# Silu and residual ahead of a state-space loop, shifted tiles written by the arithmetic itself, and a last sum put together early

**Profiler page.** How to read it: one execution, slowest core, us unless ns; L and a number is a source line. 1 busy time by engine, 2 the same in 40 slices (tenths; PEclk the granted TensorE clock), 3 DMA queues, 4 the chain that set the end, 5 groups by cost and what they waited for, 6 DMA issues and landing times. The chain is left out here.

```text
span 519.7 us, 7173 instructions; the slowest of 8 cores (507.6 to 519.7 us)
## 1 busy us (share of the span) xinstructions
PE 410.5 (79%) x2128; PEld 254.8 (49%) x2128; DVE 422.7 (81%) x788; ACT 346.8 (67%) x594; POOL 344.4 (66%) x267
## 2 busy tenths in 40 slices
PE   7998328777777777777777777788998988998985
PEld 4744314444444444444444444446456866556863
DVE  1747869999999999999999999955687756577843
ACT  2139238888888888888888888961555833535831
POOL 2140399999999999999999999841542423442320
PEclk9699659999999999999999999997997999997999
DMA  7701853333333333333333332001430000030000
GB/s 202 197 2 22 252 202 123 122 122 122 121 122 122 122 124 126 124 127 122 121 132 123 122 127 93 2 0 35 189 81 1 1 1 1 1 82 0 1 1 23
DMA packets 16025, 46.97 MB, mean 90 GB/s; under 512 B 2290, under 2 KB 5028, under 8 KB 15604
## 3 DMA queue, kind: packets, MB, share of 16 engines
q1 hardware_dynamic: 15524, 46.11, 26.6%
q0 software_dynamic: 176, 0.33, 0.4%
q10 hardware_dynamic: 288, 0.08, 0.1%
HBM read 44.11 MB, written 0.57 MB: 86 GB/s over the span
## 5 line engine op out<-in xcount | busy, mean ns | idle before, releaser
L1420 POOL TENSOR_TENSOR arena<-arena 128x836 f32<-128x836 f32 x128 | 248.0, 1959 | 28.8 <-DVE arena L1117 27.8
L1160 DVE TENSOR_TENSOR_SCAN arena<-ps,arena 128x580 f32<-128x580 f32 x128 | 181.9, 1421 | 2.4
L846 ACT ACTIVATE ps<-arena 128x1024 f32<-128x1024 f32 x128 | 143.3, 1119 | 49.0 <-DVE arena L1160 37.7
L550 PE MATMUL ps<-ident,arena 128*128 128x128 f32 x512 | 82.3, 284 | 77.4 <-DVE arena L1160 61.5
L557 PE MATMUL ps<-arena,ident 128*128 128x512 f32 x256 | 132.1, 599 | 0.7 <-ACT arena L856 0.7
L550 PEld LDWEIGHTS ps<-ident,arena 128*128 128x128 f32 x512 | 54.9, 143 | 139.8 <-DVE arena L1160 113.2
L856 ACT ACTIVATE arena<-ps,arena 128x256 f32<-128x256 f32 x256 | 105.1, 460 | 1.3 <-PE ps L550 1.2
L1151 DVE SCALAR_TENSOR_TENSOR arena<-ps,arena 128x444 f32<-128x444 f32 x128 | 76.1, 595 | 0.6 <-DVE arena L1143 0.6
L1471 POOL TENSOR_TENSOR arena<-arena 128x512 f32<-128x512 f32 x18 | 18.7, 1041 | 40.0 <-DVE arena L1287 40.0
L557 PEld LDWEIGHTS ps<-arena,ident 128*128 128x128 f32 x256 | 39.2, 193 | 1.4 <-ACT arena L856 1.4
L1143 DVE TENSOR_TENSOR arena<-ps,arena 128x376 f32<-128x376 f32 x64 | 34.8, 545 | 6.0 <-DMA arena<-b_rows 5.9
(11 more groups left out here) (198 smaller groups left out, 572.8 us busy)
## 6 DMA issues: line engine op xcount, KB each, us to landing
arena<-b_rows SPq DMA_DIRECT2D x64, 512.0 KB, 3.6
arena<-c_rows SPq DMA_DIRECT2D x1, 2176.0 KB, 14.7
arena<-arena SPq DMA_DIRECT2D x4, 512.0 KB, 5.6
first_weights<-in_k_tables SPq DMA_DIRECT2D x1, 1280.0 KB
arena<-in_k_tables SPq DMA_DIRECT2D x1, 1280.0 KB
first_weights<-in_ffn_wqkv SPq DMA_DIRECT2D x1, 768.0 KB
arena<-in_ffn_wqkv SPq DMA_DIRECT2D x1, 768.0 KB
xT<-in_x SPq DMA_DIRECT2D x2, 256.0 KB, 5.0
```

Of the source, the lines that this page charges most:

```text
L550: mm = pe.transpose(bank[:, b * DI + m * P:b * DI + (m + 1) * P], hst[G % STATES][:, m, tokens], ident[:])
L846: act.activation(decay(m), steps[:, m, :], ACT.Exp, scale=A[:, m, G:G + 1]).then_inc(s["da_ok"], 1)
L1160: dve.tensor_tensor_scan(hst[G % STATES][:, m, :], decay(m)[:, WARM:], dBu[G % 3][:, m, WARM:], start[:, G % 2, m:m + 1], ALU.mult, ALU.ad ...
L1420: pool.tensor_tensor(dBu[G % 3][:, m, EARLY:], du[:, m, EARLY:], B_row[G % ROWS_B][:, EARLY:], ALU.mult)\
```

**Old kernel.**

- time, median of 3 runs: 520.02 us (519.54 to 522.65)
- profiled execution: time, span of its slowest core: 523.76 us, 519.7 us
- spans of the 8 cores: 507.6 to 519.7 us
- VectorE busy: 422.7 us (81%)
- TensorE busy (matmul): 410.5 us (79%)
- ScalarE busy: 346.8 us (67%)
- GpSimd busy: 344.4 us (66%)

**Task.**

```python
h = layernorm(x) * (1 + ca) + sa
# mamba(h): residual = h
xi, z = split(layernorm(h) @ W_in)
u = silu(conv(xi)); B, C, delta = projections of u
for t: state = state * exp(delta * A) + (delta * u) * B;  y = state . C
mamba = h + ((y + u * D) * silu(z)) @ W_out
x = x + ga * mamba(h)

h = layernorm(x) * (1 + cb) + sb
for each of 2 layers:                       # ffn(h)
    s = shift_token(h)      # second half of the features one token later
    h = h + local_attention(rotary(l2norm(s @ wq, s @ wk)), s @ wv) @ wo
    s = layernorm(shift_token(h))
    a, g = split(s @ w1 + b1)
    h = h + (a * gelu(g)) @ w2 + b2
x = x + gb * ffn(h)
```

**Patch.**

- The silu of z is taken by ScalarE where z was copied out of PSUM ahead of the loop (with a table load there); the table load and the two silu after the loop go.
- GpSimd multiplies `hres` by the gate and adds it to `xT` ahead of the loop; the four matmuls of the residual after the loop go.
- `shifted` writes `hs` and `fs` by the operation that makes the values (norm scaling, sum with PSUM), once for each half of the partitions; the full-width `hf` is written after them. In the block norm the product with the flag (`at["flag"]`) for the first 64 tokens is folded into scale and shift (`early_mod`), so those columns take an operation of their own.
- In the last layer `(hf + b2) * gate` and its sum with `xT` are made around the norm's scaling, and after the last projection one operation is left.
- Some waits are added or renamed to suit.

```diff
@@ tensor
-            for ch in range(NC2):
-                pe.matmul(ps[:, 4 + ch, 0:LW], ident[:], chunk(hres, ch, LW, WARM), start=True, stop=False)
+            pe.wait_ge(s["h_ok"], HALVES * NS)
...
                     mm = pe.matmul(ps[:, 4 + ch, 0:LW], w_out[:, m, :], chunk(zs[:, m, :], ch, LW),
-                                   start=False, stop=(m == HALVES - 1))
+                                   start=(m == 0), stop=(m == HALVES - 1))
@@ tensor, project
+                if j == 1 and l:
+                    pe.wait_ge(s["f_out"], NC2 * (l - 1) + ch + 2)
@@ tensor, ffn "dev"
                     if ch:
                         pe.wait_ge(s["f_in"], K)
+                    else:
+                        pe.wait_ge(s["attn_ok"], K + 1)
@@ scalar, ahead of the loop
+            table(act, SILU)
             act.wait_ge(s["z_ps"], 1)
-            act.copy(zt.rearrange("p a n -> p (a n)"), banks(6)).then_inc(s["zs_ok"], 1)
+            act.activation(zt.rearrange("p a n -> p (a n)"), banks(6), ACT.Silu).then_inc(s["zs_ok"], 1)
...
@@ scalar, after the loop
-            table(act, SILU)
-            act.activation(zt.rearrange("p a n -> p (a n)"), zt.rearrange("p a n -> p (a n)"), ACT.Silu)\
-                .then_inc(s["silu_z"], 1)
-            act.activation(zs[:, :, 0:UPRIGHT], zs[:, :, 0:UPRIGHT], ACT.Silu).then_inc(s["silu_z"], 1)
             for k in range(T_PAIRS):
                 turned_outputs(NS - 1, k)
@@ vector
+            for j in range(2):
+                dve.tensor_scalar(early_mod[:, j:j + 1], mod[:, 3 + j:4 + j], at["flag"], None, ALU.mult)
...
+            def shifted(ch, make, dst, inc):
+
+                c0, c1 = ch
+                make(dst[0:DH, c0:c1], slice(0, DH), c0, c1)
+                last = min(c1, AW - 1)
+                make(dst[DH:P, c0 + 1:last + 1], slice(DH, P), c0, last).then_inc(s[inc], 1)
+
+            def block_norm(ch):
+
+                n, cols = CW, ln_cols(2, ch)
...
+                own.done(dve.tensor_tensor(lnA[:, cols], lnA[:, cols], ps[:, 6 + ch, 0:n], ALU.mult))
+                own.wait()
+
+                def scaled_norm(out, rows, a, b):
+                    at0 = ch * BANK - ch * CW
+                    if a < WIN:
+                        dve.tensor_scalar(out[:, 0:WIN - a], lnA[rows, at0 + a:at0 + WIN], early_mod[rows, 1:2],
+                                          early_mod[rows, 0:1], ALU.mult, ALU.add)
+                        out, a = out[:, WIN - a:], WIN
+                    return dve.tensor_scalar(out, lnA[rows, at0 + a:at0 + b], mod[rows, 4:5], mod[rows, 3:4],
+                                             ALU.mult, ALU.add)
+
+                shifted((ch * CW, (ch + 1) * CW), scaled_norm, hs, "hs_ok")
+                scaled_norm(hf[:, ch * CW:(ch + 1) * CW], slice(0, P), ch * CW, (ch + 1) * CW).then_inc(s["batch_ok"], 1)
@@ vector, ffn "wo"
-                    dve.tensor_tensor(hf[:, c0:c1], hf[:, c0:c1], ps[:, WO_BANKS[ch], 0:width], ALU.add).then_inc(s["attn_ok"], 1)
-                    dve.wait_ge(s["attn_ok"], K + 1)
-                    dve.tensor_copy(fs[0:DH, c0:c1], hf[0:DH, c0:c1])
-
-                    a, b = c0 + (ch > 0), min(c1 + 1, AW)
-                    dve.tensor_copy(fs[DH:P, a:b], hf[DH:P, a - 1:b - 1]).then_inc(s["fs_ok"], 1)
+                    def attended(out, rows, a, b):
+                        return dve.tensor_tensor(out, hf[rows, a:b], ps[rows, WO_BANKS[ch], a - c0:b - c0], ALU.add)
+
+                    shifted((c0, c1), attended, fs, "fs_ok")
+                    dve.wait_ge(s["fs_ok"], K + 1)
+                    attended(hf[:, c0:c1], slice(0, P), c0, c1).then_inc(s["attn_ok"], 1)
@@ vector, ffn "norm"
                     dve.tensor_tensor(fdev[:, 0:width], fdev[:, 0:width], ps[:, 5, 0:width], ALU.mult)\
                         .then_inc(s["f_norm"], 1)
+                    if l == LAYERS - 1:
+                        dve.wait_ge(s["attn_ok"], K + 1)
+                        rest = hf[:, c0:c1]
+                        dve.tensor_scalar(rest, rest, at["b2"][:, l:l + 1], gate[:, 1:2], ALU.add, ALU.mult)\
+                            .then_inc(s["rest_sum"], 1)
                     dve.wait_ge(s["f_norm"], K + 1)
                     dve.tensor_scalar(fin[:, c0:c1], fdev[:, 0:width], at["ln_g"][:, l:l + 1],
                                       at["ln_b2"][:, l:l + 1], ALU.mult, ALU.add).then_inc(s["f_in"], 1)
+                    if l == LAYERS - 1:
+                        dve.wait_ge(s["rest_sum"], ch + 1)
+                        own_cols = xT[:, A0 + c0:A0 + c1]
+                        dve.tensor_tensor(own_cols, own_cols, hf[:, c0:c1], ALU.add).then_inc(s["rest_ok"], 1)
@@ vector, ffn "w2"
-                    dve.scalar_tensor_tensor(hf[:, c0:c1], ps[:, W2_BANKS[ch], 0:width], at["b2"][:, l:l + 1], hf[:, c0:c1],
-                                             ALU.add, ALU.add).then_inc(s["f_out"], 1)
-                    dve.wait_ge(s["f_out"], K + 2)
                     if l < LAYERS - 1:
-                        shift(ch)
+
+                        def layer_out(out, rows, a, b):
+                            return dve.scalar_tensor_tensor(out, ps[rows, W2_BANKS[ch], a - c0:b - c0],
+                                                            at["b2"][rows, l:l + 1], hf[rows, a:b], ALU.add, ALU.add)
+
+                        shifted((c0, c1), layer_out, hs, "hs_ok")
+                        dve.wait_ge(s["hs_ok"], NC2 + K + 1)
+                        layer_out(hf[:, c0:c1], slice(0, P), c0, c1).then_inc(s["f_out"], 1)
                     else:
-                        dve.scalar_tensor_tensor(xT[:, A0 + c0:A0 + c1], hf[:, c0:c1], gate[:, 1:2],
+                        dve.wait_ge(s["rest_ok"], ch + 1)
+                        dve.scalar_tensor_tensor(xT[:, A0 + c0:A0 + c1], ps[:, W2_BANKS[ch], 0:width], gate[:, 1:2],
                                                  xT[:, A0 + c0:A0 + c1], ALU.mult, ALU.add).then_inc(s["end_ok"], 1)
@@ gpsimd, ahead of the loop
+            pool.wait_ge(s["gate_ok"], 1)
+            pool.wait_ge(s["ln_dev"], NC2 * 2)
+            pool.tensor_tensor(hres[:, WARM:], hres[:, WARM:], gate[:, 0:1].broadcast_to([P, LIVE]), ALU.mult)\
+                .then_inc(s["pool_step"], 1)
+            pool.wait_ge(s["pool_step"], 2)
+            pool.tensor_tensor(xT[:, WARM:], xT[:, WARM:], hres[:, WARM:], ALU.add).then_inc(s["pool_step"], 1)
```

More of the change, by code:

```diff
@@ L191, in adaln_block @@
         mod = sb("mod", [P, 6])
+        early_mod = sb("early_mod", [P, 2])
         gate = sb("gate", [P, 2])
@@ L310, in adaln_block @@
         names = """consts_in centre_in x0_in x1_in vecs_in warm_up mod_in mamba_in attn_in silu_c mod_ps mod_sb consts_ok prep_ok a_ok
-            ln_dev ln_sq ln_var_ps ln_eps ln_rstd ln_bc ln_kept hres_ok xn_ok xi_ps conv_ok xc_ps z_ps u_ok zs_ok
+            ln_dev ln_sq ln_var_ps ln_eps ln_rstd ln_bc ln_kept hres_ok gate_ok xn_ok xi_ps conv_ok xc_ps z_ps u_ok zs_ok
             wxt_ps wxt_ok wstep_ps wstep_ok bc_ps bc_ok b_out c_out c_in dt_ps sp_abs sp_y sp_t sp_relu sp_ok du_ok up_free up_acc
-            ct_ps ct_ok dbu_ok dbp_ok tail_ok da_ok h_ok hc_ok y_acc ht_ps ht_ok yt_acc y_up silu_z gated gated_t back_ps gated_up
+            ct_ps ct_ok dbu_ok dbp_ok tail_ok da_ok h_ok hc_ok y_acc ht_ps ht_ok yt_acc y_up gated gated_t back_ps gated_up
             mix_ps x1_ok batch_ok
@@ L317, in adaln_block @@
             sim_ps max_ok exp_ok sum_ok rsum_ok prob_ok pt_ps pt_ok o_ps o_ok wo_ps attn_ok fs_ok
-            f_dev f_sq f_kept f_var f_eps f_rstd f_bc f_norm f_in ag_ps g_ok ff_ok w2_ps f_out
+            f_dev f_sq f_kept f_var f_eps f_rstd f_bc f_norm f_in rest_sum rest_ok ag_ps g_ok ff_ok w2_ps f_out
             end_ok stored
@@ L723, in ffn @@
                     if f == 0 and K:
-                        pe.wait_ge(s["f_out"], K + 1)
+                        if K <= NC2 * (LAYERS - 1):
+                            pe.wait_ge(s["f_out"], K + 1)
+                        else:
+                            pe.wait_ge(s["end_ok"], K - NC2 * (LAYERS - 1))
                     apart = row_banks(ch, 1, l == LAYERS - 1) != row_banks(ch, 0, l == LAYERS - 1)
@@ L833, in _ @@
                 act.activation(spL[:, m, :], spY[:, m, :], ACT.Ln, bias=epsv[:, 1:2]).then_inc(s["sp_ok"], 1)
+            table(act, SILU)
             act.wait_ge(s["z_ps"], 1)
-            act.copy(zt.rearrange("p a n -> p (a n)"), banks(6)).then_inc(s["zs_ok"], 1)
+            act.activation(zt.rearrange("p a n -> p (a n)"), banks(6), ACT.Silu).then_inc(s["zs_ok"], 1)
             act.wait_ge(s["z_ps"], 2)
-            act.copy(zs[:, :, 0:UPRIGHT], ps[:, 4, 0:HALVES * UPRIGHT].rearrange("p (a n) -> p a n", a=HALVES))\
-                .then_inc(s["zs_ok"], 1)
+            act.activation(zs[:, :, 0:UPRIGHT], ps[:, 4, 0:HALVES * UPRIGHT].rearrange("p (a n) -> p a n", a=HALVES),
+                           ACT.Silu).then_inc(s["zs_ok"], 1)
             act.wait_ge(s["ct_ps"], 1)
```

(35 more changed lines are left out.)

**Estimate beforehand.** VectorE was taken to limit the unchanged 64-step loop; the change acts on serial stretches around it. 0.15 - 1.4 - 0.3 - 0.3 + 0.2 - 0.6 - 0.25 + 0.4 = -2.1 us, from 520.0 to 517.9 us, range 515.8 to 520.4.

**After the run.** New time over old: 0.9962, so close to no change.

The changed kernel takes 519.31 us (median of 12 runs) against 521.86 us of the kernel before (median of 12), ratio 0.9962 (95% interval 0.9944 to 0.998), which is 2.0 us less (1.0 to 2.9). The medians take in a few executions in a slower state of the chip (three of the kernel before, two of the kernel after), and the ratio compares the other ones alone, whose means are 521.10 and 519.14 us. The profiled execution took 519.07 us; its spans by core are 510.4 to 516.1 us, against 507.6 to 519.7 before.

A forecast was written before the change was run, and what follows sets the result against it.

The forecast's parts named there:

- the loop's end: Behind the state loop: silu with its table load and the residual's matmuls leave the chain, together about 1.4 us saved.
- the silu's 0.7: Loop's end: ScalarE's last turned copies could start about 1.3 us sooner, but TensorE's second turn comes late; 0.7 us counted.
- The residual: Loop's end: four matmuls, 1.14 us of TensorE between the sums and the turns back, go; 0.7 us counted.
- The table load ahead of the loop: ScalarE's added load, about 1.3 us, should be hidden, as step 0's second decay waits 3.91 us for VectorE.
- The two small products ahead of the loop: Two tiny VectorE products ahead of the loop cost 0.1 to 0.2 us, entered as 0.15.
- The block norm's 0.3 us: Norm ahead of the first layer: writing hs directly, not after scale, flag product and two copies, saves about 0.3 us.
- The handover to layer 1: Passage from layer 0 to layer 1: saves 0.3 us.
- The full-width sums: The full-width sum now following each shifted tile gives about 0.2 us back.
- the last sum: Last layer: the final sum loses one of its two 0.55 us steps, saving 0.6 us.
- 0.25 for the shifted tile: Last layer: the shifted fs saves 0.25 us.
- the rest sum: Last layer: standing ahead of fin, it delays the first projection and the "wo" behind it by about 0.4 us.
- The feared case: Extra VectorE work costs about 0.4 us in six places, load's 1.3 us uncovered: about 521.5 us; over 1% slower 0.03.

**Why the prediction held, and where its steps missed.**

The prediction was 517.9 us, 2.1 less than 520.0, within 1% and a little faster. Measured: 519.31 us, ratio 0.9962 (0.9944 to 0.998), 2.0 us less. The size came out, and for the loop's end the mechanism too. That the sum is so close is partly luck: behind the loop the stretches add up to 2.56 us less where the forecast's terms give 2.25, the norm ahead of the first layer gave 0.3 us less than forecast, and the loop's end and a part of the last layer gave 0.2 and 0.3 us more. The time itself is 1.4 us above the forecast's 517.9, since the kernel before had been taken at 520.02 us from three runs and twelve gave 521.86.

**The main cause is the loop's end.** The silu of z with its table load, and four residual matmuls, lay on a serial chain of ScalarE, TensorE and VectorE. From the end of the last scan to VectorE's first sum into xT the kernel took 8.54 us before and 6.92 us after on every core, 1.62 us less. With the silu alone moved it took 7.90 us, with the residual alone 7.61, with both and nothing else 6.92 (and that kernel was 2.7 us faster than before, 1.7 to 3.7). With both put back and the rest of the change kept it took 8.54 again, and that kernel was only 1.0 us faster (0.2 to 2.0). The prediction said 0.7 for each and 1.4 together. Its reason for the silu's 0.7 is borne out: ScalarE takes up the last turned states 1.3 us sooner (0.75 us behind the scan instead of 2.07), but TensorE's second turn starts 1.64 us behind the scan in both kernels, ScalarE then waits 0.69 us for it, and the sums end only 0.64 us sooner. The residual was put too low: its four matmuls stood directly ahead of the turns back and delayed them by 0.95 us. The two gains hardly overlap, 0.64 + 0.93 = 1.57 of 1.62 us.

**The table load ahead of the loop is hidden, as forecast.** ScalarE still waits 3.34 us for VectorE ahead of the second decay of step 0. The first scan itself waits for neither: VectorE waits 3.6 to 6.8 us, by core, for the DMA that brings a row of B. The two small products ahead of the loop (0.15 us in the sum) take 0.21 us each, and no cost of theirs can be seen: the start of the loop differs by 3 to 5 us between the cores of one execution.

**The block norm's 0.3 us did not come.** The forecast had the norm ahead of the first layer save 0.3 us by writing the shifted tile (the copy with half of the features one token later) directly. This is the step that failed. The stretch from its product to layer 0's first product went from 4.79 to 4.77 us. Writing the shifted tile directly needs four operations where the flag's 64 columns are apart: a 64-column one takes 0.30 us where a 256-column one takes 0.40. So the tile is ready 1.82 us behind the start of the product instead of 1.94, and TensorE starts 2.07 us behind it instead of 2.20. Of these 0.13 us, 0.11 are gone again by VectorE's first product, which starts 0.20 us after ScalarE's square has ended and not 0.09; why is open. The Trainium skill ("VectorE: DVE Perf Modes", section "The TRN2 errata — SBUF-src ops pay a fixed extra latency per instruction") says that VectorE's operations from SBUF pay a fixed cost per instruction, so that it weighs most on small operands. These two durations agree with it.

**The handover to layer 1** was put at 0.3 us and gave 0.19 for the first chunk of tokens (6.63 to 6.44); the second chunk, which wasn't counted, gave 0.14 (20.64 to 20.50). **The full-width sums** behind the tiles were put at 0.2 us; the stretches that hold them behind the attention's output product ("wo") grew by 0.06 us in each layer, 0.12 together.

**The last layer** was forecast with 0.6 for the last sum, 0.25 for the shifted tile, and 0.4 given back by the rest sum (the running sum plus the bias, times the gate, now made ahead of the last projection). The last sum gave 0.58 (from the last projection's result to VectorE's end 1.13 to 0.55).

The rest sum was to hold up fin, the norm's output, and behind it the projections and the second chunk's "wo", by 0.4 us. It did so in the first chunk, but by 0.19 (4.25 to 4.44): fin ends 1.07 us behind the start of the norm's product instead of 0.87, and "wo", which follows the projections without a wait, starts at 2.09 us instead of 1.90. The second chunk lost 0.22 in the same way (7.12 to 7.34), which wasn't counted. That the two make 0.41 is luck. With the rest sum placed behind fin the second chunk returned to 7.11 us, but the first stayed at 4.50: there "wo" waits 0.39 us for VectorE's copy of the last window's attention output, which comes behind the moved operations and ends 0.25 us later than in the whole change.

The stretch between, from the second chunk's "wo" to its norm's product, took 6.06 us instead of 6.60: 0.54, not 0.25. The tile gave 0.19 of this: TensorE starts on it 1.04 us into the stretch instead of 1.23. The other 0.35 is a step that the prediction left out. Before, the norm's product stood behind the two operations of the first chunk's final sum in VectorE's queue; now there is one, VectorE is free early and waits 0.34 us for TensorE, and the product starts 0.82 us behind that sum's start instead of 1.17. With tiles and last sum alone the stretch took 6.06 as well. With the residual alone, and these operations as before, it took 6.35, so 0.25 us of the 0.35 can also be had without removing the operation; how that comes about is open.

All terms measured behind the loop sum to -1.62 - 0.02 - 0.19 - 0.14 + 0.12 - 0.58 + 0.41 - 0.54 = -2.56 us, inside the interval of the time (1.0 to 2.9 us less). Whether the 0.56 us by which the time gained less is noise or a later start of the loop isn't shown. The feared case, the table load uncovered and every extra VectorE operation on the path, didn't occur: the load was hidden, and the extra full-width sums cost 0.12 us in all. It had been put at 521.5 us, but its own terms (six times 0.4 and 1.3 of cost against 2.85 of gain) give 520.9 from 520.0.

**What to carry to other kernels.**

At the end of a long loop, look at the chain engine by engine and ask of each instruction on it whether its inputs were ready long before; here a table load, two activations and four matmuls were, and moving them to idle stretches gave 1.62 us. Price each removal by how much earlier the next engine can start and not by its length: 2.6 us of ScalarE's work gave 0.64 us, 1.14 us of TensorE's gave 0.93, and one run for each showed that here the two simply add up. Extra work taken off the end costs time at its new place through what stands behind it in that engine's queue. Look there for every instruction that another engine waits for, and not only for the first: moving the rest sum behind fin freed one chunk, and in the other the next such instruction became the late one. Putting it behind that one too wasn't run.

**What the runs showed of the hardware.**

TensorE's granted clock moves whole stretches by more than this change. From the first row maximum of layer 0 to the first "wo" sum the cores of one execution took 21.64 to 24.53 us, the same program throughout. Two cores of the kernel before in that stretch (columns: the stretch, its length, busy us of PE, PEld, DVE, ACT and POOL with their instructions, PEclk, DMA share, GB/s):

```profile
382.45:404.09 21.64, 18.55 (x196) 15.97 (x199) 19.58 (x46) 16.16 (x42) 7.30 (x7) 1.00 0.00 1
```

```profile
390.17:414.70 24.53, 22.22 (x198) 18.63 (x198) 19.25 (x45) 16.48 (x42) 7.28 (x7) 0.86 0.00 1
```

At a mean granted clock of 1.00 all of it ran at the higher level of 2.4 GHz; at 0.86 a part ran at the lower one of 1.2 GHz, and the stretch took 2.89 us longer. The sixteen cores of the two profiled executions fall in three groups: 21.64 us at 1.00 (two cores), 22.87 to 22.92 us at 0.93 (six), and 23.74 to 24.53 us at 0.86 (eight). Why one core has it and another not, these runs don't settle.

With the residual moved and VectorE's operations left as they were, the norm's product of the last layer's second chunk started 0.40 us behind the operation ahead of it and not 0.65 us, on all eight cores. The trace before shows 0.17 us ahead of the product as "issue", waiting for nothing that it records. What closes it is open.
